# Layer 2 of a two-layer graph network: row statistics and normalisation moved to later chunks, rows stored one block later

**Profile.** One profiled execution on the slowest core, in us unless ns is written; L12 is line 12 of the kernel. 1 busy time (PEld: TensorE's weight loads), 2 busy tenths in 40 slices (PEclk: granted clock), 3 DMA queues, 4 the chain that ended last, 5 costly groups with the idle time before them and its releaser, 6 DMA issues.

```text
span 801.7 us, 10358 instructions
## 1 busy us (share of the span) xinstructions
PE 792.4 (99%) x3591; PEld 658.3 (82%) x3591; DVE 425.7 (53%) x487; ACT 343.6 (43%) x365; POOL 8.8 (1%) x14
## 2 busy tenths in 40 slices
PE   9999999999999999999999999999999999999997
PEld 7888888888888888888888888887888888887876
DVE  6854444444454354544544556546565654656563
ACT  6744444444444444444435334343443434333441
POOL 0000000000000000000000000000000000000000
PEclk9999999999999999999999999999999999999999
DMA  9964655546546464464655667696876768687661
GB/s 334 390 234 160 214 176 176 195 157 209 184 156 211 157 209 157 168 224 159 207 171 211 208 169 260 253 287 235 257 262 181 260 248 284 235 262 258 180 248 47
DMA packets 82513, 172.29 MB, mean 215 GB/s; under 512 B 35008, under 2 KB 40256, under 8 KB 82496
## 3 DMA queue, kind: packets, MB, share of 16 engines
q1 hardware_dynamic: 81920, 171.53, 62.7%
q10 hardware_dynamic: 576, 0.52, 0.2%
HBM read 159.98 MB, written 12.06 MB: 215 GB/s over the span
## 4 chain that ended last, share of the span: by engine, by line
issue 97%; PE 2%; DVE 1%; POOL 0%; POOLq 0%; ACT 0%; DVEq 0%
PE acc L690 1%; PE acc L692 1%; PE acc L691 1%; POOL rstd L677 0%; DVE feat_lo L463 0%; DVE chunk_lo L463 0%; POOLq L58 0%; DVE stats L554 0%; POOL rstd L682 0%; ACT norm L385 0%; POOLq L675 0%; DVE act_t L526 0%; DVE last_stats L557 0%; DVE norm L600 0%; DVE var_eps L559 0%
## 5 line engine op out<-in xcount | busy, mean ns | idle before, releaser
L463 DVE TENSOR_TENSOR chunk_lo<-raw,chunk_hi 128x1024 fp32r<-128x1024 f32 (+1 forms) x260 | 312.0, 1207 | 288.5 <-ACT chunk_hi L315 287.0
L315 ACT ACTIVATE chunk_hi<-raw 128x1024 fp32r<-128x1024 f32 x252 | 267.1, 1060 | 394.2 <-PE acc L692 341.3
L690 PE MATMUL acc<-chunk_hi,z_hi 128*128 128x512 f32 (+1 forms) x520 | 201.3, 387 | 2.2 <-DVE chunk_lo L463 2.1
L691 PE MATMUL acc<-chunk_lo,z_hi 128*128 128x512 f32 (+1 forms) x520 | 200.7, 386 | 0.0
L692 PE MATMUL acc<-chunk_hi,z_lo 128*128 128x512 f32 (+1 forms) x520 | 200.6, 386 | 0.0
L690 PE MATMUL acc<-chunk_hi,x_hi 128*128 128x512 f32 x510 | 198.5, 389 | 0.0
L691 PE MATMUL acc<-chunk_lo,x_hi 128*128 128x512 f32 x510 | 198.5, 389 | 0.0
L692 PE MATMUL acc<-chunk_hi,x_lo 128*128 128x512 f32 x510 | 198.4, 389 | 0.0
L690 PEld LDWEIGHTS acc<-chunk_hi,z_hi 128*128 128x128 f32 x520 | 97.7, 188 | 23.9 <-DVE chunk_lo L463 4.5
L692 PEld LDWEIGHTS acc<-chunk_hi,z_lo 128*128 128x128 f32 x520 | 97.7, 188 | 19.6
L691 PEld LDWEIGHTS acc<-chunk_lo,z_hi 128*128 128x128 f32 x520 | 97.7, 188 | 19.6
(11 more groups left out here) (75 smaller groups left out, 363.9 us busy)
## 6 DMA issues: line engine op xcount, KB each, us to landing
raw<-adj_t SPq DMA_DIRECT2D x252, 512.0 KB, 3.4
feat_raw<-x_t SPq DMA_DIRECT2D x8, 512.0 KB, 4.7
h_t<-act_t SPq DMA_DIRECT2D x8, 512.0 KB, 3.7
feat_raw<-h_t SPq DMA_DIRECT2D x8, 512.0 KB, 5.6
res_h<-h_t SPq DMA_DIRECT2D x8, 512.0 KB, 4.9
res_x<-x_t SPq DMA_DIRECT2D x8, 512.0 KB, 5.7
pre_norm<-squares SPq DMA_DIRECT2D x28, 128.0 KB, 4.7
row_in<-pre_norm SPq DMA_DIRECT2D x7, 512.0 KB, 6.8
```

The lines of the kernel that those rows point to most:

```text
L315: nc.scalar.activation(chunk_hi[c % RING][:], raw[c % RING][:], ACT.Copy).then_inc(hi_ready, 1)
L463: return nc.vector.tensor_tensor(out=out_lo, in0=src, in1=hi.bitcast(F32), op=ALU.subtract)
L690: nc.tensor.matmul(dst, sh, mh, start=start, stop=False, skip_group_check=resumed)
L691: nc.tensor.matmul(dst, sh, ml, start=False, stop=False, skip_group_check=resumed)
```

**Starting point.**

| quantity | value |
| --- | --- |
| median of 3 executions | 804.77 us (804.16 to 805.07) |
| the profiled execution's own time | 803.54 us |
| its span in the trace | 801.7 us |
| TensorE matmul busy | 792.4 us (99%) |
| VectorE busy | 425.7 us (53%) |
| ScalarE busy | 343.6 us (43%) |
| GpSimd busy | 8.8 us (1%) |
| mean granted TensorE clock | 0.998 of full speed |
| DMA over the span | 172.29 MB, mean 215 GB/s |

**Computes.**

```python
def _graph_conv(feats, adj, W, b):
    agg = adj @ feats
    cat = jnp.concatenate([feats, agg], axis=-1)
    return jax.nn.relu(jnp.einsum('nd,df->nf', cat, W) + b)
h = _graph_conv(x, adj, W1, b1)
out = jax.nn.relu(_graph_conv(h, adj, W2, b2) + h)
...
x = _layernorm(x + out, axis=-1)
```

**Patch.** In layer 2 the function `normalize` of VectorE is cut in two. The statistics, up to `var_eps`, stand behind chunk number 12 (counted from 0, the thirteenth) instead of behind number 10; shift and normalisation stand behind number 14. ScalarE's half of the normalisation moves from behind number 12 to behind number 15. SyncE stores the rows of a block not at chunk 15 of the next block but at chunk 4 of the one after that, and those of the last block but one behind the loop. The waits for earlier stores move from the end of a block to just ahead of the normalisation, and the block with number 1 is taken out of the loops.

```diff
-    NORM_READY_AT = 10
-    NORM_AT = 12
-    OUT_AT = CHUNKS - 1
+    STATS_AT = 12
+    SHIFT_AT = 14
+    NORM_AT = CHUNKS - 1
+    OUT_AT = 4
...
-                    if c == OUT_AT and layer == 1 and not first:
-                        store_rows(b - 1)
+                    if c == OUT_AT and layer == 1 and not first and not isinstance(b, int):
+                        store_rows(b - 2)
...
             load_block(1, 0, first=True)
-            with sp.Fori(1, BLOCKS) as b:
+            load_block(1, 1)
+            with sp.Fori(2, BLOCKS) as b:
                 load_block(1, b)
+            store_rows(LAST - 1)
...
             def normalize(b):
+                if not isinstance(b, int):
+                    act.wait_ge(out_stored[1], 16 * b)
                 act.wait_ge(shift_ready, b + 1)
...
             def act_t_free(layer, b, first):
                 if layer == 0:
                     act.wait_ge(h_stored, 16 * b)
-                if layer == 1 and not first:
-                    act.wait_ge(out_stored[1], 16 * b)
...
             split_block(1, 0, first=True)
-            with act.Fori(1, BLOCKS) as b:
+            split_block(1, 1)
+            with act.Fori(2, BLOCKS) as b:
                 split_block(1, b)
-            act.wait_ge(out_stored[0], 16 * LAST)
+            for pair in range(2):
+                act.wait_ge(out_stored[pair], 16 * LAST)
...
-            def normalize(b):
+            def statistics(b):
                 dve.wait_ge(row_landed, 16 * (b + 1))
...
                 nc.vector.scalar_tensor_tensor(out=var_eps[:], in0=spread[:], scalar=1.0 / D,
                                                in1=diff[:], op0=ALU.mult,
                                                op1=ALU.add).then_inc(eps_ready, 1)
+
+            def normalize(b):
                 dve.wait_ge(rstd_ready, b + 1)
                 nc.vector.scalar_tensor_tensor(out=shift[:], in0=mean[:], scalar=-1.0, in1=rstd[:],
                                                op0=ALU.mult, op1=ALU.mult).then_inc(shift_ready, 1)
+                if not isinstance(b, int):
+                    dve.wait_ge(out_stored[0], 16 * b)
                 for j in range(PAIR):
...
-                    if layer == 1 and not first and c == NORM_READY_AT:
+                    if layer == 1 and not first and c == STATS_AT:
+                        statistics(b - 1)
+                    if layer == 1 and not first and c == SHIFT_AT:
                         normalize(b - 1)
...
                     dve.wait_ge(spread_stored, 16 * (P // QUAD) * b)
-                    dve.wait_ge(out_stored[0], 16 * b)
...
             split_block(1, 0, first=True)
-            with dve.Fori(1, BLOCKS) as b:
+            split_block(1, 1)
+            with dve.Fori(2, BLOCKS) as b:
                 split_block(1, b)
...
+            pool.wait_ge(norm_ready[1], LAST)
             for piece in range(2):
```

**Effect.** The kernel now needs 0.58% less time.

The changed kernel takes 799.62 us, the kernel before 804.74 us, both medians of six executions; the ratio is 0.9942 with a 95% interval of 0.9929 to 0.9954. One of the six executions of the changed kernel took 1342.17 us at a mean granted clock of 0.557, against 0.998 or 0.999 in the others, and is left out of the ratio.

What follows compares the result with a forecast made beforehand. TensorE, busy for 99% of the span, was taken to bound the kernel, so only its pauses could be won: 3.5 us taken back, 0.2 given for new small waits, 804.77 - 3.3 = 801.5 us, range 800.6 to 803.7.

Steps and rivals of the forecast that it cites:

- TensorE alone bounds the kernel, and only its stops can be won: Whole kernel: TensorE's matmuls are busy for 99% of the span at clock 0.998, so only its pauses can be won.
- A fifth of the waits seen at the weight loads is hidden by the pipeline: Layer 2 weight loads: of 4.3 to 4.5 us of waits, about a fifth is hidden by matmuls still in the pipeline.
- 3.3 us off the median: Layer 2, ahead of chunk 11's split: 3.5 us taken back less 0.2 for new waits, so 804.77 - 3.3 = 801.5 us.
- 0.2 us given for new small waits: Moved work among later chunks of layer 2, whose splits have some 1.5 us to spare each: new small waits cost 0.2 us.
- the rival by which they would stop TensorE by 1 us a block: Behind chunks 12 to 14: late split or load stops TensorE 1 us in seven blocks, about 807 us; slower given 0.06.
- Each wait taken away, and TensorE's extra work: Layer 2: landing waits (11.4 us, seven blocks) go, power passes behind two splits, TensorE meanwhile multiplies the block's own features.
- The later stores are off the path: Output stores of layer 2, moved later: claimed to be off the path, with no us given for them.

**Why the forecast had the sign right and the size wrong.**

**Main cause of the measured outcome.** VectorE did a whole normalisation between the splits of chunks 10 and 11 of layer 2: it waited up to 1.7 us for rows to land and 1.1 us for GpSimd's power, and worked for about 3 us, besides the split of the block's own features. In the block read closely the split of chunk 11 started 8.1 us after that of chunk 10. TensorE, which is busy for 99% of the span, began its last matmul on chunk 10 at 543.37 us, was due on chunk 11 0.23 us later, at 543.6, and began it at 544.34, when that split was done. The change starts the split of chunk 11 2.3 us after that of chunk 10. Moving VectorE's and ScalarE's normalisation two chunks and one chunk later, with nothing else changed, took 799.98 us; undoing the moves, with the later stores kept, took 804.90 us, as the kernel before (804.73 beside it). So the moves are the cause, and the stores are not. ScalarE's move was not needed: two kernels that leave ScalarE's half behind chunk 12, one with VectorE's work cut and one without its wait for rows, took 799.79 and 799.68 us.

**TensorE alone bounds the kernel, and only its stops can be won: held.** No stop ahead of chunk 11 is left after the change, and the profiled execution took 799.60 us. Three profiled executions with stops give the same rest, each by its own time less its own stops: 803.54 - 3.50 = 800.04, 803.49 - 3.64 = 799.85, and, with the old places but later stores, 805.72 - 5.6 = 800.1.

**A fifth of the waits seen at the weight loads is hidden by the pipeline: held.** The weight loads of the trace that the forecast read waited 4.5 us, and the matmul starts lost 3.50.

**3.3 us off the median: the failed step.** The forecast took the stops of one profiled execution, 3.5 us, from the median of three executions, 804.77 us. But the profiled execution had taken only 803.54 us itself, as the table of the kernel before showed. The stops differ from execution to execution: in one trace five blocks stopped, in two others all seven, for 3.5 to 5.6 us in all. The right sum was 803.54 - 3.5 = 800.0 us, which the changed kernel's 799.6 us bears out within 0.4. A median execution of the kernel before held, by its 804.7 less 800.0, about 4.7 us of stops; that is worked out, since no trace caught an execution at the median. The traces bear it out from either side: 3.5 us in one of 803.5 us and, with the old places but later stores, 5.6 us in one of 805.7 us. The spread of the executions fits: 19 of the kernel before ran from 802.88 to 808.96 us, four of a kernel with only the moves from 799.45 to 800.11.

What varied from block to block was not VectorE's hold, the time from its split of chunk 10 to its split of chunk 11: it was 7.9 to 8.2 us in all 21 blocks of the three traces with stops. What varied was the lead, how long before TensorE was due on chunk 11 the split of chunk 10 had begun. A stop came to what the hold and the split of chunk 11 together took beyond the lead: in the block read closely 8.1 and 1.2 less 8.6, about 0.7 us, against 0.74 in the trace. With a lead of 9.6 us TensorE did not stop; with 8.2 us it lost about 1.2 us. In 20 of the 21 blocks ScalarE's rounding of chunk 10 had waited for the load of that chunk, up to 2.98 us in the trace that the forecast read. Why these loads land at different times stays open.

**0.2 us given for new small waits: missed.** There were none. Statistics, residual sums and normalisation close together behind chunks 12 to 14 made no split so late that TensorE stopped, and the rival by which they would stop TensorE by 1 us a block did not come about. Not even the whole normalisation in one piece behind chunk 12 did: with it the kernel took 799.54 us without a stop.

**Each wait taken away, and TensorE's extra work, were named as reasons: more than was needed.** Leaving everything ahead of chunk 11 but taking away the wait for landing rows (VectorE read a tile of its own in their place, so the values are others) gave 799.68 us; leaving statistics and that wait there but putting shift and normalisation behind chunk 11 gave 799.79 us. Either cut shortens the hold by some 1.8 us, and the longest stop seen was 1.3 us. That TensorE multiplies the block's own features ahead of chunk 12 gives the moved work more room, but no run needed it to be without stops.

**The later stores are off the path: held.** With the places put back and only the stores later, the ratio was 1.0004 (0.9990 to 1.0017).

**What to carry to other kernels.**

When one engine is the bound and its stops come from late neighbours, sum the stops from start to start in the trace and take them from the time of that same profiled execution, not from the median: that gives the floor, and executions above that floor are then likely to hold more stops, as the one of 805.7 us with 5.6 us did here. Side work on an engine that runs its program in order harmed here only by what the hold and the next split took beyond the lead that the split before had on TensorE. So several ways out were equal (a later place, a cut, one wait less: 799.98, 799.79 and 799.68 us), and the changed kernel, which takes the first two together, won no more (799.62 us).

**What the runs showed of the hardware.**

GpSimd's power took 1.01 us in every block where VectorE stood waiting for it, and 1.95 us where it ran beside a split of VectorE. In both kernels below it is 128 x 4 elements; by tile `rstd` (duration in ns, least, median, most), first the kernel before:

```profile
L677 POOL TENSOR_TENSOR rstd<-var_eps,minus_half x7: 1006/1007/1018, 493.0 to 773.9; 128x4 f32<-128x4 f32 x7
```

and the changed kernel:

```profile
L688 POOL TENSOR_TENSOR rstd<-var_eps,minus_half x7: 1920/1952/1961, 496.2 to 773.6; 128x4 f32<-128x4 f32 x7
```

In one block of the changed kernel the power began at 542.37 us, 0.14 us after VectorE's split at 542.23, which took 1.22 us as ever; the power was the one that grew. In the kernel with the shift right behind chunk 11 it took 1.95 us as well, beside the split of the block's own features. No instruction waited for the longer power, since the shift comes two splits later; so it cost nothing, and its length is known from its own record alone. The Trainium skill's page "SBUF — State Buffer" (section "Who interferes with whom") says that a VectorE instruction with two SBUF inputs contends with a GpSimd instruction that reads SBUF, and that the later one to issue is held up. The trace agrees: the split reads `raw` and `chunk_hi`, the power reads SBUF and starts second, and it is 0.94 us longer. That the port is the cause was not tested by itself.
